# Attention weights prepared behind the last tile, as f16 pairs that stay in SBUF

## The chip, the cores and the metric

The kernel runs on one core of a Trainium2 chip (trn2). What is measured is the time of one execution on the device, in microseconds. The core has five engines with queues of their own: TensorE (PE, matrix products into the eight banks of PSUM), VectorE (DVE), ScalarE (ACT), GpSimd (POOL) and SyncE (SP, which here issues every transfer). They run side by side and wait for one another by semaphores alone, and each queue is worked off in order.

## The reference

A decoder block over x of 4 x 1024 rows and 512 columns in float32, with a context of 4 x 64 rows. Cut to what matters (biases and the scaling are left out):

```
x = x + mixer(layernorm(x))        # in_proj, causal grouped convolution, gate, layernorm, fc, cproj, out_w
x = x + xattn(layernorm(x), ctx)   # q = x Wq + bq, k = ctx Wk + bk, v = ctx Wv + bv; 8 heads of 64
                                   # softmax(q k^T) v Wo + bo, with a mask
x = x + moe(layernorm(x))          # 8 experts by the largest logit, capacity 512, one shared matrix We
```

For each batch the query projection and the keys can be folded into one matrix M = Wq k^T (512 x 8 heads x 64 keys), the query bias and the keys into a row of score biases (hbias), and the values and the output projection into VW = v Wo per head. The attention stage then needs, for each row of x, one product with M, a softmax and one product with VW.

## The kernel before

Nearly all products are made of f16 pairs: a float32 value is split into its f16 rounding (hi) and the f16 of what is left (lo), and `product3` (lines 61 to 70) issues hi·hi, hi·lo and lo·hi into one bank. The lines 67 to 69 of the profile are these three. A split takes one ACT instruction (hi) and one DVE instruction (lo).

The work has three stages. Every engine's queue runs them one behind the other.

- **Preparation** (`prep_*`, lines 338 to 652). SP loads the context, Wk, the small vectors, Wv, Wq, fc, Wo and the convolution's weights into raw buffers. TensorE makes, in float32 products, k (lines 415 to 422), v (424 to 428), hbias (430 to 434), M (436 to 441) and VW (443 to 448). ACT and DVE split each result of M and VW into pairs, and SP stores the pairs to DRAM (`m_dram`, `vw_dram`, lines 365 and 369), since the place that they need in SBUF is still that of the mixer's weights. The f16 splits of fc and the convolution stand between these evacuations in the ACT and DVE queues. Then come the loads of out_w, cproj, x and in_w. FC_B, FC_G and OUT_B are bias rows of the mixer (lines 450 to 481), and four W2 products fold cproj and out_w (lines 484 to 497). Transposes of the first tile of x stand between them. POOL computes the difference of two convolution taps (line 404), which is split too.
- **Eight tiles of 512 rows** (`a_*`, lines 683 to 1082): per tile eight groups of input projection, convolution and gate, then fc, the layernorm's statistics, the out_w and W2 products and the residual. POOL keeps running sums of h and of its square over the eight groups (`hsum`, `qsum`, lines 1046 to 1054), starting at group 0 from a buffer of zeros. Behind the convolutions of the last tile SP loads the stored pairs of M and VW from DRAM into the places of in_w and of the convolution's and fc's weights.
- **Attention and experts** (`b_*`, lines 1155 to 1480): a software pipeline of 32 blocks of 128 rows. In step k block k-4 has its score product (`S_AT`), block k-6 its probabilities transposed and multiplied with VW (`PV_AT`), k-7 and k-8 the experts. Each engine's queue has all of a step's parts in a fixed order. DVE's stage begins with the mask (line 1371); POOL's first sum and score bias (lines 1342, 1330) wait for it.

Of the kernel before, what the change touches and what calls it, by code (L numbers as in the profile page):

```python
# [13 lines left out]
P = 128  # L14
B, S, D = 4, 1024, 512
I = 1024
# [28 lines left out]
PROB_SCALE = 2.0 ** 12  # L45

# [26 lines left out]
def bass_decoder_kernel(  # L73
# [7 lines left out]
    m_dram = nc.dram_tensor("m_scratch", (B, P, 2, KD, HEADS * KEYS), F16).ap()  # L81
    vw_dram = nc.dram_tensor("vw_scratch", (B, P, 2, PAIRS, D), F16).ap()

    top = ExitStack()
    with top:
# [11 lines left out]
        hbias = sb("hbias", [P, B, HEADS * KEYS])  # L97
        masku = sb("masku", [P, NSUB, KEYS], mybir.dt.uint8)
        tri = sb("tri", [P, P], BF16)
        ones_b = sb("ones_b", [P, P], BF16)  # L100
# [16 lines left out]
        fc_w = conv_fc_w[:, 2 * GROUPS * TAPS * P:].rearrange("p (t k n) -> p t k n", t=2, k=KI)  # L117
        m_w = in_w[:, :, :, :].rearrange("p t k n -> p (t k n)").rearrange(
# [14 lines left out]
        zero = mb("zero", [P, TILE])  # L133
# [24 lines left out]

        m_landed, vw_landed = [[sem(f"{n}_landed_first"), sem(f"{n}_landed_rest")] for n in ("m", "vw")]
# [60 lines left out]
        def residual(pool, t, half):  # L220
            for s in range(SUBS):
# [7 lines left out]
        raw0 = pb("raw0", [P, (KD - 1) * 2 * I])  # L229
        raw1 = pb("raw1", [P, 4 * KD * D])  # L230

        kbd = xs[:, 0, :, :].rearrange("p c (b n) -> p c b n", b=B)
        vbd = w2[:, :, :, :].rearrange("p t k n -> p (t k n)").bitcast(F32).rearrange(
            "p (c b n) -> p c b n", c=PAIRS, b=B)
        raw2 = xs[:, 1, :, :].rearrange("p s d -> p (s d)")
        ctx = xn[:, 0:2, :].rearrange("p s d -> p (s d)").rearrange("p (k n) -> p k n", k=KD)
        VW_SLOTS = 4
        vw_stage = xT[:, :, :, :].rearrange("p t k n -> p (t k) n").rearrange("p (s t) n -> p s t n", s=VW_SLOTS)
# [10 lines left out]
        raw_in = [raw0[:, k * 2 * I:(k + 1) * 2 * I] for k in range(KD - 1)] + [raw2]  # L250
        raw_conv = raw0[:, 0:GROUPS * TAPS * P]
        raw_fc_half = [r.rearrange("p (k n) -> p k n", n=MID) for r in (raw0[:, GROUPS * TAPS * P:], raw2)]
        raw_fc = [raw_fc_half[k // (KI // 2)][:, k % (KI // 2), :] for k in range(KI)]
        wk_r, wv_r, wq_r, wo_r = [raw1[:, n * KD * D:(n + 1) * KD * D].rearrange("p (k n) -> p k n", k=KD)
                                  for n in range(4)]

        m_stage = [raw1[:, n * KD * D:(n + 1) * KD * D].bitcast(F16).rearrange(
            "p (b t n) -> p b t n", b=B, t=2) for n in range(2)]
# [5 lines left out]
        names = ["small", "k0", "k1", "wv", "wq", "wo", "in0", "in1", "conv", "fc", "outw", "cproj"]  # L264
# [11 lines left out]
        m_stored = [sem(f"m_stored{n}") for n in range(2)]  # L276
        vw_stored = [sem(f"vw_stored{n}") for n in range(VW_SLOTS)]

        K_JOB, V_JOB, HB_JOB, M_JOB = 0, KD, 2 * KD, 2 * KD + PAIRS  # L280
        VW_JOB = M_JOB + KD * PAIRS

        FC_B_JOB, FC_B_COL_JOB, FC_G_JOB, OUT_B_JOB, FC_G_COL_JOB = [VW_JOB + B * PAIRS + n for n in range(5)]
# [9 lines left out]
        FC_PIECE, CONV_PIECE = 0, FC_N  # L293
        CONV_D_PIECE = FC_N + CONV_N
        OUT_PIECE = CONV_D_PIECE + 1
        CPROJ_PIECE = OUT_PIECE + OUT_N
        CPROJ_N = 4
        IN_PIECE = CPROJ_PIECE + CPROJ_N
# [3 lines left out]
        def piece(n):  # L302

            if n < CONV_PIECE:
                k = n
                return fc_w[:, 0, k, :], fc_w[:, 1, k, :], raw_fc[k], g256[:, k:k + 1]
            if n == CONV_D_PIECE:
                hi, lo = [conv_d[:, t, :, :, :].rearrange("p g k o -> p (g k o)") for t in range(2)]
                return hi, lo, raw_conv_d, W_SCALE
            if n < OUT_PIECE:  # L310
                q = n - CONV_PIECE
                hi, lo = [conv_w[:, t, 4 * q:4 * q + 4, :, :].rearrange("p g k o -> p (g k o)") for t in range(2)]
                return hi, lo, raw_conv[:, q * CONV_PIECE_SIZE:(q + 1) * CONV_PIECE_SIZE], W_SCALE
            if CPROJ_PIECE <= n < IN_PIECE:
                q = slice((n - CPROJ_PIECE) * KI // CPROJ_N, (n - CPROJ_PIECE + 1) * KI // CPROJ_N)
                hi, lo = [cproj[:, t, q, :].rearrange("p k n -> p (k n)") for t in range(2)]
                return hi, lo, raw_cproj[:, q, :].rearrange("p k n -> p (k n)"), W_SCALE
            if n < IN_PIECE:
                q = n - OUT_PIECE
                hi, lo = [out_w[:, t, 4 * q:4 * q + 4, :].rearrange("p k n -> p (k n)") for t in range(2)]  # L320
                return hi, lo, raw_out[:, 4 * q:4 * q + 4, :].rearrange("p k n -> p (k n)"), W_SCALE
            k = n - IN_PIECE
            return in_w[:, 0, k, :], in_w[:, 1, k, :], raw_in[k], W_SCALE

        def m_out(n):

            m, c = n // PAIRS, n % PAIRS
            return m_stage[m % 2][:, :, :, c * P:(c + 1) * P]

        def vw_out(n):  # L330
            return vw_stage[:, n % VW_SLOTS, :, :]

# [5 lines left out]
        def prep_sp(sp):  # L338
            kn = "(k p) n -> p k n"
            for n in range(2):  # L340
                q = slice(2 * n, 2 * n + 2)
                sp.dma_start(ctx[:, q, :], ctxT.rearrange(kn, p=P)[:, q, :]).then_inc(landed[f"k{n}"], 16)
                sp.dma_start(wk_r[:, q, :], Wk.rearrange(kn, p=P)[:, q, :]).then_inc(landed[f"k{n}"], 16)
# [10 lines left out]
            sp.dma_start(wv_r, Wv.rearrange(kn, p=P)).then_inc(landed["wv"], 16)  # L354
            sp.dma_start(wq_r, WqT.rearrange(kn, p=P)).then_inc(landed["wq"], 16)
# [3 lines left out]
            sp.dma_start(wo_r, Wo.rearrange(kn, p=P)).then_inc(landed["wo"], 16)  # L359
# [6 lines left out]
            out_raw = out_wT.rearrange(kn, p=P)  # L366
            for n in range(B * PAIRS):
                sp.wait_ge(p_evac, VW_JOB + n + 1)
                sp.dma_start(vw_dram[n // PAIRS, :, :, n % PAIRS, :], vw_out(n)).then_inc(vw_stored[n % VW_SLOTS], 16)
                if n == 1:  # L370

                    sp.wait_ge(m_stored[0], 16 * B * KD // 2)
                    sp.wait_ge(m_stored[1], 16 * B * KD // 2)
                if n in (1, 7):
                    q = slice(0, KI // 2) if n == 1 else slice(KI // 2, KI)
                    sp.dma_start(raw_out[:, q, :], out_raw[:, q, :]).then_inc(landed["outw"], 16)

            sp.dma_start(raw_cproj, cproj_w.rearrange(kn, p=P)).then_inc(landed["cproj"], 16)

            sp.dma_start(xs[:, 0, :, :], x_v[0, 0]).then_inc(x_landed[0], 16)  # L380

            sp.wait_ge(p_whi, OUT_PIECE)
            sp.wait_ge(p_wlo, OUT_PIECE)
# [1184 lines left out]
```

## Time and profile before

| | us |
|---|---|
| median of 3 runs | 1357.63 (1356.92 to 1359.75) |
| profiled execution | 1360.81 |
| its span | 1359.0 |
| PE, products | 1312.6 (97%) |
| DVE | 825.3 (61%) |
| ACT | 547.1 (40%) |
| POOL | 492.4 (36%) |

The profile is of one execution. Times are microseconds from the start of its span. PEld is TensorE's loading of weights, beside its products. The time in square brackets behind a row of the timeline is how long the engine stood idle before it and what ended that. The products are pipelined: one of 512 columns is shown with 0.38 us, but the next begins 0.22 us later. The granted clock is a share of TensorE's 2.4 GHz.

### The profile page before, as it was taken

The numbers are of one execution on the slowest core, as the hardware profiler recorded it, in microseconds if no ns is written. First come the engines' busy times: TensorE is split into PE (matmuls) and PEld (weight loads), VectorE is DVE, ScalarE is ACT, GpSimd is POOL, SyncE is SP. The second block draws the span as 40 slices with busy tenths as digits, with TensorE's granted clock in tenths as the row PEclk, the third lists the DMA queues.
The fourth block names the chain that finished last, engine by engine and source line by source line (L and its number), as shares of the span: only waits on it lengthen the run. The fifth ranks groups of instructions, "written<-read, shape, count | busy, mean of one in ns | idle before, by whom it ended". The sixth has DMA issues, their size and how long they took to land. (4 is left out here: it accounts for less than half of the span.)

```text
span 1359.0 us, 20836 instructions
## 1 busy us (share of the span) xinstructions
PE 1312.6 (97%) x7112; PEld 690.9 (51%) x7112; DVE 825.3 (61%) x2012; ACT 547.1 (40%) x1375; POOL 492.4 (36%) x509
## 2 busy tenths in 40 slices
PE   8789999999999999999999999999997999999997
PEld 5234554555555555455555445545553555555553
DVE  5865752863564385266358437527635888888875
ACT  1544431432343243143234224314324666666652
POOL 1002430340241043034124203403405677777764
PEclk9999999999999999999999999999998999999999
DMA  8780001000100100100010010010322121111111
GB/s 289 222 298 31 1 1 63 1 1 1 63 1 0 63 1 1 38 26 0 1 62 1 0 63 1 1 38 25 156 93 102 32 62 48 60 48 59 49 40 40
DMA packets 33280, 70.73 MB, mean 52 GB/s; under 512 B 4016, under 2 KB 12976, under 8 KB 30256
## 3 DMA queue, kind: packets, MB, share of 16 engines
q1 hardware_dynamic: 33200, 69.65, 14.8%
q8 instruction: 51, 0.84, 0.3%
q14 instruction: 29, 0.24, 0.1%
HBM read 44.48 MB, written 25.17 MB: 51 GB/s over the span
## 5 line engine op out<-in xcount | busy, mean ns | idle before, releaser
L67 PE MATMUL bank<-xT,in_w 128*128 128x512 f16 x512 | 194.0, 379 | 1.8 <-DVE xT L209 1.7
L69 PE MATMUL bank<-xT,in_w 128*128 128x512 f16 x512 | 194.0, 379 | 0.0
L68 PE MATMUL bank<-xT,in_w 128*128 128x512 f16 x512 | 194.0, 379 | 0.0
L1051 POOL TENSOR_TENSOR hsum<-hsum,hh 128x512 f32<-128x512 f32 x56 | 71.4, 1274 | 208.8 <-DVE hh L950 208.8
L1046 POOL TENSOR_TENSOR hsum<-zero,hh 128x512 f32<-128x512 f32 x8 | 10.2, 1272 | 354.7 <-DVE hh L950 354.7
L954 DVE SCALAR_TENSOR_TENSOR hT<-hh,hT 128x512 f16<-128x512 f32 x64 | 77.4, 1209 | 44.5 <-ACT hT L876 44.5
L67 PE MATMUL bank<-hT,conv_fc_w 128*128 128x512 f16 x256 | 97.0, 379 | 0.0
L68 PE MATMUL bank<-hT,conv_fc_w 128*128 128x512 f16 x256 | 97.0, 379 | 0.0
L69 PE MATMUL bank<-hT,conv_fc_w 128*128 128x512 f16 x256 | 97.0, 379 | 0.0
L67 PE MATMUL bank<-out_w,hT 128*128 128x512 f16 x256 | 97.0, 379 | 0.0
L68 PE MATMUL bank<-out_w,hT 128*128 128x512 f16 x256 | 97.0, 379 | 0.0
L69 PE MATMUL bank<-out_w,hT 128*128 128x512 f16 x256 | 97.0, 379 | 0.0
L1296 ACT ACTIVATE ex<-sc,mx 128x64 f32<-128x64 f32 x256 | 85.4, 334 | 27.5 <-DVE mx L1425 27.3
L1054 POOL TENSOR_TENSOR qsum<-qsum,sq 128x512 f32<-128x512 f32 x56 | 96.3, 1719 | 0.0
L876 ACT ACTIVATE hT<-hh 128x512 f16<-128x512 f32 x64 | 40.3, 630 | 138.4 <-DVE hh L950 138.4
L854 ACT ACTIVATE cv<-bank 128x512 f16<-128x512 f32 x64 | 37.3, 583 | 142.3 <-PE bank L69 142.3
L997 DVE SCALAR_TENSOR_TENSOR xs<-bank,xs 128x512 f32<-128x512 f32 x32 | 22.1, 692 | 97.1 <-PE bank L69 97.1
L69 PEld LDWEIGHTS bank<-xT,in_w 128*128 128x128 f16 x512 | 50.1, 98 | 60.4
L67 PEld LDWEIGHTS bank<-xT,in_w 128*128 128x128 f16 x512 | 50.1, 98 | 57.6 <-issue 2.5
L68 PEld LDWEIGHTS bank<-xT,in_w 128*128 128x128 f16 x512 | 50.1, 98 | 55.1
L67 PE MATMUL bank<-cv,conv_fc_w 128*128 128x257 f16 (+1 forms) x256 | 69.6, 272 | 1.1 <-DVE tails L929 1.1
L69 PE MATMUL bank<-cv,conv_fc_w 128*128 128x257 f16 (+1 forms) x256 | 69.9, 273 | 0.0
(233 smaller groups left out, 3185.4 us busy)
## 6 DMA issues: line engine op xcount, KB each, us to landing
xs<-in_x_dram SPq DMA_DIRECT2D x8, 1024.0 KB, 5.3
x_scratch<-xs SPq DMA_DIRECT2D x8, 1024.0 KB, 3.9
out_dram<-xs SPq DMA_DIRECT2D x32, 256.0 KB, 2.0
xs<-x_scratch SPq DMA_DIRECT2D x24, 256.0 KB, 3.1
m_scratch<-raw SPq DMA_DIRECT2D x16, 256.0 KB, 2.8
vw_scratch<-xT SPq DMA_DIRECT2D x16, 256.0 KB, 3.7
in_w<-m_scratch SPq DMA_DIRECT2D x4, 1024.0 KB, 7.0
conv_fc_w<-vw_scratch SPq DMA_DIRECT2D x4, 1024.0 KB, 7.0
```

Of the source, the lines that this page charges most:

```text
L67: pe.matmul(out, l_hi, r_hi, start=start and n == 0, stop=False)
L68: pe.matmul(out, l_hi, r_lo, start=False, stop=False)
L69: mm = pe.matmul(out, l_lo, r_hi, start=False, stop=stop and n == last)
L854: act.activation(cv[:, g % 2, 0:2, HALO:HALO + HALF], bank[0][:, :].rearrange("p (i q) -> p q i", q=2), ACT.Copy, scale=P_SCALE / (W_SCALE ...
L876: act.activation(hT[:, 0, q, :], hh[:, q % 2, :], ACT.Copy, scale=H_SCALE / (P_SCALE * W_SCALE)).then_inc(h_hi, 1)
L954: dve.scalar_tensor_tensor(hT[:, 1, g, :], hh[:, g % 2, :], H_SCALE / (P_SCALE * W_SCALE), hT[:, 0, g, :], ALU.mult, ALU.subtract).then_in ...
L997: dve.scalar_tensor_tensor(xs[:, half, s, :], bank[OUT_BANK[s]][:, :], 1.0 / (H_SCALE * W_SCALE), xs[:, half, s, :], ALU.mult, ALU.add).th ...
L1046: pool.tensor_tensor(hsum[:, :], zero[:, :], hh[:, 0, :], ALU.add).then_inc(h_sum, 1)
L1051: pool.tensor_tensor(hsum[:, :], hsum[:, :], hh[:, g % 2, :], ALU.add).then_inc(h_sum, 1)
L1054: pool.tensor_tensor(qsum[:, :], qsum[:, :], sq[:, g % 2, :], ALU.add).then_inc(q_sum, 1)
L1296: e = act.activation(ex[:, (k - S_AT) % 4, h, :], sc[:, q, h, :], ACT.Exp, scale=-1.0, bias=mx[:, q, h:h + 1], accum_out=su[:, q, h:h + 1])
```

## The change

- The preparation holds no attention work any more: no loads of the context, Wk, Wv, Wq and Wo ahead of the first tile, no products of K, V, hbias, M and VW, no stores to DRAM. SP's order becomes the small loads, fc, out_w, cproj, convolution, x, in_w. The splits of the convolution stand behind those of cproj. The splits of fc, which stood between the evacuations of M, come first.
- The context, Wk and Wv are loaded behind the first tile's x, into a new buffer `stage`. In the last tile ACT splits them behind the last convolution, DVE behind the third part of m (ahead of the third part of xT). Wq and Wo are loaded into the place of in_w when the last input projection is done, and split at the end of the tile, in front of DVE's output sums. We is loaded there too.
- Behind the last tile TensorE makes K, V, hbias and M as products of f16 pairs. ACT evacuates K and V (`kt`), copies them in two half-height pieces into block-diagonal buffers and DVE makes the low parts. M's pairs are written to where the attention stage reads them; there is no trip through DRAM.
- VW is made inside the attention stage by `context_weights`, which stands on TensorE, ACT and DVE at the head of step 6, behind the score products of the first two blocks. The first transpose of probabilities waits for all 16 evacuations.
- To make room, `tb` and `mm_s` take the buffers of `gate` and `sq`, `dif` and `q2b` take `tmp2`'s, and POOL's running sums begin at group 1 with the sum of groups 0 and 1, without the zeros.

Taken out of the preparation, the first products and SP's stores:

```diff
-            for k in range(KD):
-                if k % 2 == 0:
-                    pe.wait_ge(landed[f"k{k // 2}"], 32)
-                for m in range(KD):
-                    mm = pe.matmul(slot(K_JOB + m)[:, 0:B * KEYS], wk_r[:, k, m * P:(m + 1) * P], ctx[:, k, :],
-                                   start=(k == 0), stop=(k == KD - 1))
...
-            for m in range(KD):
-
-                sp.wait_ge(p_evac, M_JOB + PAIRS * (m + 1))
-                for b in range(B):
-                    sp.dma_start(m_dram[b, :, :, m, :], m_stage[m % 2][:, b, :, :]).then_inc(m_stored[m % 2], 16)
```

The order of the splits on ACT in the preparation; DVE's is the same:

```diff
+            for k in range(FC_N):
+                split(FC_PIECE + k)
             act.activation(cb16[:, 0, :], cproj_bv, ACT.Copy, scale=W_SCALE).then_inc(p_cb, 1)
             act.wait_ge(landed["outw"], 32)
             for n in range(OUT_N):
...
             for n in range(CPROJ_N):
                 split(CPROJ_PIECE + n)
+            act.wait_ge(landed["conv"], 16)
+            for n in range(CONV_N):
+                split(CONV_PIECE + n)
+            act.wait_ge(p_dif, 1)
+            split(CONV_D_PIECE)
```

SP in the last tile:

```diff
             sp.wait_ge(ipg, TILES * GROUPS)
-            sp.dma_start(m_w[:, 0], m_dram[0]).then_inc(m_landed[0], 16)
...
+            sp.dma_start(wq_raw, WqT.rearrange(kn, p=P)).then_inc(landed["wq"], 16)
+            sp.dma_start(wo_raw, Wo.rearrange(kn, p=P)).then_inc(landed["wo"], 16)
```

TensorE behind the last tile (the bias rows and M follow in the same form):

```diff
+            for job, w, piece_n in ((K_JOB, wk16, 1), (V_JOB, wv16, 2)):
+                pe.wait_ge(p_wlo, PIECES + piece_n + 1)
+                for m in range(KD):
+                    product3(pe, slot(job + m)[:, 0:B * KEYS],
+                             [(w[:, 0, k, m * P:(m + 1) * P], w[:, 1, k, m * P:(m + 1) * P],
+                               ctx16[:, 0, k, :], ctx16[:, 1, k, :]) for k in range(KD)]).then_inc(p_job, 1)
```

ACT behind the last tile, the evacuation of K and V:

```diff
+                    act.activation(kt[:, m % 2, :], att_bank(job + m)[:, 0:B * KEYS], ACT.Identity,
+                                   bias=bkv16[:, n, m:m + 1], scale=scale).then_inc(p_evac, 1)
+                    act.wait_ge(p_evac, job + m + 1)
+                    for q in range(2):
+                        r = slice(64 * q, 64 * q + 64)
+                        ins = act.activation(bd[r, 0, m, :, r], kt[r, m % 2, :].rearrange("p (b n) -> p b n", b=B),
+                                             ACT.Copy)
+                    ins.then_inc(p_hi, 1)
```

TensorE in the attention stage:

```diff
                 if real(p):
                     if isinstance(b, int) and p == 0:
-                        a_over(pe)
+                        pe.wait_ge(p_evac, ALL_JOBS)
                     pe.wait_ge(pr_done, p + 1)
...
+            def context_weights(pe):
+                pe.wait_ge(p_wlo, PIECES + 5)
+                pe.wait_ge(kv_lo, 2 * KD)
+                for n in range(B * PAIRS):
+                    b, c = n // PAIRS, n % PAIRS
+                    pe.wait_ge(p_evac, VW_JOB + max(n - 6, 0))
+                    product3(pe, vw_bank(n)[:, :],
+                             [(vbd[:, 0, c, b, :], vbd[:, 1, c, b, :], wo16[:, 0, c, :], wo16[:, 1, c, :])])\
+                        .then_inc(p_job, 1)
```

## Rows read from the trace of the kernel before

**Rows 1.** The page, busy time: us, share of the span, instructions.
```profile
PE 1312.6 (97%) x7112; PEld 690.9 (51%) x7112; DVE 825.3 (61%) x2012; ACT 547.1 (40%) x1375; POOL 492.4 (36%) x509
```
**Rows 2.** Windows by stage: length, busy time per engine, granted clock, DMA share, GB/s.
```profile
0.00:114.70 114.70, 92.80 (x313) 47.13 (x314) 77.78 (x104) 51.18 (x67) 10.98 (x14) 0.97 0.71 244
114.70:1024.20 909.50, 908.20 (x4832) 478.11 (x4833) 486.28 (x998) 297.70 (x578) 244.84 (x184) 1.00 0.07 27
1024.20:1051.10 26.90, 17.14 (x77) 8.08 (x75) 13.65 (x32) 13.65 (x56) 16.93 (x17) 0.89 0.38 129
```
**Rows 3.** Timeline of TensorE, preparation: start, length, line, operation, count, idle before.
```profile
5.35 10.04 PE L419 MATMUL bank<-xn,raw 128*128 128x256 f32 x32 [5.35 <-DMA raw<-in_Wk_dram]
...
71.33 3.60 PE L453 MATMUL bank<-xs,vec 128*128 128x512 f32 x8
...
114.68 0.38 PE L67 MATMUL bank<-xT,in_w 128*128 128x512 f16 x1 [1.66 <-DVE xT L209]
```
**Rows 4.** Timeline of SP, the issue of loads in the preparation.
```profile
2.79 0.47 SPq L345 DMA_DIRECT2D vec<-in_conv_b_dram  x1
...
8.99 0.43 SPq L354 DMA_DIRECT2D raw<-in_Wv_dram  x1
...
15.85 2.72 SPq L360 DMA_DIRECT2D raw<-in_conv_wT_dram  x1
```
**Rows 5.** DMA issues: count, KB each, median us from issue to landing.
```profile
raw<-in_conv_wT_dram SPq DMA_DIRECT2D x1, 2048.0 KB, 16.7
...
raw<-in_Wv_dram SPq DMA_DIRECT2D x1, 1024.0 KB, 7.6
```
**Rows 6.** Timeline of the preparation's later half, DVE and ACT.
```profile
80.48 2.28 DVE L573 SCALAR_TENSOR_TENSOR out_w<-raw,out_w 128x2048 f16<-128x2048 f32 x1
...
88.44 4.63 DVE L573 SCALAR_TENSOR_TENSOR raw<-raw 128x1024 f16<-128x1024 f32 x4 [5.07 <-ACT raw L508]
...
97.68 2.93 ACT L187 ACTIVATE xn<-xs,nb,rs 128x512 f32<-128x512 f32 x4
```
**Rows 7.** Timeline around POOL's difference of taps, and VW's evacuation: DVE, then POOL.
```profile
31.96 5.69 DVE L573 SCALAR_TENSOR_TENSOR conv_fc_w<-raw,g,conv_fc_w 128x512 f16<-128x512 f32 x2
...
39.97 1.40 DVE L573 SCALAR_TENSOR_TENSOR conv_fc_w<-raw,g,conv_fc_w 128x512 f16<-128x512 f32 x2
...
53.25 2.48 DVE L608 SCALAR_TENSOR_TENSOR xT<-bank,xT 128x512 f16<-128x512 f32 x4
...
32.58 4.52 POOL L404 TENSOR_TENSOR xn<-raw 128x2048 f32<-128x2048 f32 x1 [27.50 <-DMA raw<-in_conv_wT_dram]
```
**Rows 8.** Timeline of the last tile, TensorE and DVE.
```profile
1000.27 0.68 DVE L990 SCALAR_TENSOR_TENSOR mT<-mm_s,mT 128x512 f16<-128x512 f32 x1
...
1008.25 0.60 PE L172 MATMUL bank<-ident,xn 128*128 128x128 f32 x4
...
1016.66 0.69 DVE L997 SCALAR_TENSOR_TENSOR xs<-bank,xs 128x512 f32<-128x512 f32 x1 [6.45 <-PE bank L69]
```
**Rows 9.** Timeline from the last tile's W2 products on, TensorE, then DVE.
```profile
1013.87 0.38 PE L67 MATMUL bank<-w,mT 128*128 128x512 f16 x1
...
1024.23 0.38 PE L67 MATMUL bank<-in_w,xT 128*128 128x512 f16 x1
...
1035.08 1.01 PE L1190 MATMUL bank<-ident,ex 128*128 128x128 f32 x4 [2.39 <-POOL ex L1361]
...
1024.43 0.69 DVE L997 SCALAR_TENSOR_TENSOR xs<-bank,xs 128x512 f32<-128x512 f32 x1 [1.90 <-PE bank L69]
...
1038.19 0.23 DVE L1475 TENSOR_SCALAR rw<-ri,attends 128x8 f32<-128x8 f32 x1
```
**Rows 10.** Groups by line: an ACT evacuation of 256 columns; busy us, mean ns, idle before.
```profile
L871 ACT ACTIVATE q2b<-bank,conv_bs 128x256 f32<-128x256 f32 x64 | 30.2, 472 | 47.1 <-PE bank L69 46.8
```
**Rows 11.** Windows of TensorE behind a wait, columns as in rows 2, one engine.
```profile
1047.00:1051.00 4.00, 0.00 (x0) 0.73 0.00 0
1051.00:1052.00 1.00, 0.86 (x3) 0.50 0.00 0
```

More of the change, by code:

```diff
@@ L262, in bass_decoder_kernel @@
         cproj = raw1[:, 0:KI * D].bitcast(F16).rearrange("p (t k n) -> p t k n", t=2, k=KI)
-        names = ["small", "k0", "k1", "wv", "wq", "wo", "in0", "in1", "conv", "fc", "outw", "cproj"]
+        names = ["small", "in0", "in1", "conv", "fc", "outw", "cproj", "ctx", "wk", "wv", "wq", "wo"]
         landed = {n: sem(f"landed_{n}") for n in names}
@@ L612, in prep_dve @@
+            dve.tensor_scalar(bq16[:, 0, :], bqv, W_SCALE, None, ALU.mult).then_inc(p_vec, 1)
+            dve.wait_ge(p_vec, 6)
+            dve.scalar_tensor_tensor(bq16[:, 1, :], bqv, W_SCALE, bq16[:, 0, :], ALU.mult, ALU.subtract)\
+               .then_inc(p_vec, 1)
+            for k in range(FC_N):
+                split(FC_PIECE + k)
             dve.wait_ge(p_cb, 1)
@@ L627, in prep_dve @@
                 split(CPROJ_PIECE + n)
+            for n in range(CONV_N):
+                split(CONV_PIECE + n)
+            split(CONV_D_PIECE)
             for s in range(SUBS):
@@ new lines, in bass_decoder_kernel, with vw_bank, att_bank, m_out @@
+        K_JOB = JOBS
+        V_JOB, HB_JOB, M_JOB = K_JOB + KD, K_JOB + 2 * KD, K_JOB + 2 * KD + PAIRS
+        VW_JOB = M_JOB + KD * PAIRS
+        ALL_JOBS = VW_JOB + B * PAIRS
+        def vw_bank(n):
+            return bank[(0, 4, 5, 6, 7, 2, 3)[n % 7]]
+        def att_bank(n):
+            return bank[(0, 4, 5, 6, 1, 7, 2, 3)[(n - K_JOB) % 8]]
+        def m_out(n):
+            m, c = n // PAIRS, n % PAIRS
+            return m_w[:, :, :, m, c * P:(c + 1) * P]
+        def att_hi(act, n):
+            name, dst, raw, scale = WEIGHTS[n]
+            act.wait_ge(landed[name], 16)
+            act.activation(dst[:, 0], raw, ACT.Copy, scale=scale).then_inc(p_whi, 1)
@@ L845, in mid_part, with tile @@
                 act.activation(mT[:, 0, m, :], mm_s[:, m % 2, :], ACT.Copy, scale=MID_SCALE).then_inc(mt_hi, 1)
-            def tile(b, half):
+            def tile(b, half, last=False):
                 t = HALVES * b + half
@@ L998, in x1_part, with tile @@
                                          xs[:, half, s, :], ALU.mult, ALU.add).then_inc(x1_done, 1)
-            def tile(b, half):
+            def tile(b, half, last=False):
                 t = HALVES * b + half
@@ L1022, in tile @@
                 mt_lo_part(t, 2)
+                if last:
+                    for n in range(3):
+                        att_lo(dve, n)
                 xt_lo_part(dve, t + 1, 2)
@@ L1025, in tile @@
                 xt_lo_part(dve, t + 1, 3)
+                if last:
+                    for n in (3, 4):
+                        att_lo(dve, n)
                 for s in range(SUBS):
```

396 lines of the change are left out of this document (189 added, 207 removed).

## The prediction

> **What bounds the kernel now.** I read the page's totals first: TensorE's products fill 97% of the span [rows 1]. That mean covers unlike stages, so the busy time by stage came next, the stages cut where TensorE's work changes [rows 2]. In the eight tiles TensorE has products for 908.2 of 909.5 us at a granted clock of 1.00: what DVE, ACT or POOL gain there is worth nothing. In the preparation (to 114.7) it has them for 92.8 us, and loads run at 244 GB/s. At the crossing from the last tile to the attention stage (1024.2 to 1051.1) it has 17.1 us in 26.9. So the change is worth what it takes from the first stage less what it puts into the crossing. The tiles keep their products and their order; the merged buffers and the POOL sums that begin a group later sit behind an engine with work in 99.9% of the stage, so I cost them at nothing. If that cover failed, 1 us per tile would be 8 us.
>
> **The preparation, new order.** Its end is the first input projection, at 114.68, released by DVE's last part of xT [rows 3]. What remains is a chain, and I time it anew.
>
> *Loads.* ctx and Wk go (four issues), so the small loads start some 2.0 us earlier than 2.79, and the first megabyte behind them, fc's first half, takes the place of Wv: issued at 8.99 and landed 7.6 later, 16.6; less 2.0 that is 14.6 [rows 4, 5]. Conv landed at 15.85 + 16.7 = 32.55, 6 MB behind Wv: 2.65 us per MB. So fc is whole at 17.2, out_w at 22.5, cproj at 27.8, conv at 33.1, x at 35.8, in_w at 46.4.
>
> *First product.* FC_B now waits for fc alone: 16 f32 passes, 7.2 us by the row that has 8 in 3.60. TensorE starts unused: its first 32 passes, of half that width, took 10.04 us where the same row's pace makes 7.2 of them, though part of that may have been a wait for Wk's second half. I add 2.9 (bounds 0 and 2.9) [rows 3]: 27.3. DVE copies the row (0.7): 28.0.
>
> *DVE.* Its queue is in order, so out_w's two low parts wait behind that copy: 2 x 2.28 and 0.15, 32.7. cproj's f16 halves overwrite out_w's raw rows, so ACT waits for this and DVE gets its first cproj part at 33.8. Four parts took 4.63 [rows 6].
>
> *POOL in the way.* At 33.1, with conv landed, POOL starts its difference over 2048 columns, 4.52 us. In the trace of before two DVE splits that met it took 5.69 us; two of the same shape took 1.40 later: +4.3, DVE stood still [rows 7]. Here POOL begins while DVE waits for ACT, and holds it until 37.6: cproj's low parts end at 42.2 instead of 38.4.
> The Trainium skill (SBUF — State Buffer, "Who interferes with whom") says that a DVE operation with two SBUF inputs and a POOL operation that reads SBUF exclude each other for a whole instruction, and that issue order decides who stands. By that, POOL would stand instead if conv landed while a split already ran. Rows 7 agree for the order in which POOL has just begun. That other order is the first rival below.
>
> *Rest.* conv's two and the difference's low part, 3 x 2.28 less 0.1 of overlap: 49.0. From the end of cproj's low parts to the first normalise the trace has 97.68 - 93.07 = 4.6 (statistics, factors) [rows 6]: 53.6. From there to the first input projection, 114.68 - 97.68 = 17.0: 70.6. TensorE now stands about 5 us before the third W2 product, and behind a gap of 4 us it ran at 0.50 of full clock, the lower of its levels, 1.2 GHz [rows 11]: W2's third product would take about 2 us more, of which ACT's and DVE's in_w splits hide all but 0.4. **Preparation ends at 71.0 instead of 114.7: 43.7 saved.** Bounds: FC_B at full clock and POOL not in the way, 64 (50.7 saved). Loads at the stage's mean of 244 GB/s [rows 2] instead of 1.05 MB per 2.65 us (396 GB/s) would take 4.3 us per MB, bring conv at some 45 and, with POOL's difference and conv's three splits behind it, the end to 78 (36.7 saved); but that mean holds the pauses between loads. I take the middle chain, since each of its steps has a row of its own form.
>
> **The last tile.** ACT splits ctx, Wk and Wv behind the last convolution, ahead of a wait for the factors. DVE's three low parts (1.2 + 2 x 2.28 = 5.8) stand behind mT's third, done at 1000.95, and push xT's third part, on which the fourth transpose waits at 1008.25, to 1007.4 [rows 8]: 0.8 us of slack is left, so nothing is paid. If the splits took longer, each us beyond 0.8 is paid once. Wq and Wo: ACT is free some 0.6 behind the fourth transpose, 1009.5; one split there, priced as DVE's 2.28, and DVE's two end at 1016.3, ahead of the first output sum at 1016.66. POOL's two clears follow its r2 with nothing queued behind; SP's Wq, Wo and We loads go out on a queue that waits for this tile anyway.
>
> **The crossing.** From 1024.23 [rows 9]:
> 1. K and V: 96 f16 products of 256 columns. 48 of 512 columns took 1024.23 - 1013.87 = 10.36 us, 0.216 each; half the columns, 0.108 (an estimate): 10.4, to 1034.6. ACT's share per job is one evacuation (0.47) and two half-height copies, for which the trace has no form. The evacuation's own 256-column row, 0.47 us, is the nearest; two at about 0.4 give 1.25 per job, beside TensorE's 1.30 [rows 10]. Bounds 0.9 and 2.0.
> 2. The bias rows and M: 12 + 48 products, 13.0, to 1047.6. DVE's part is 2.48 for four, 0.62 beside TensorE's 0.65 [rows 7], so only the last evacuation shows: 1.4, to 1049.0.
> 3. DVE's mask, POOL's first sum and bias, the first two score products and softmaxes follow as they followed the last output sum, whose end was 1025.12. So this chain is 23.9 later, and DVE's second softmax factor, at 1038.42 before, ends at 1062.3.
> 4. ACT and DVE reach the value-output products only behind both softmaxes. TensorE makes its first seven in the wait, then goes at their pace: 16 x 0.62 = 9.9 on DVE, to 1072.2. The first transpose of probabilities waits for all of them: 1072.3, where before it was 1035.08. The 10.4 us of products are hidden in that wait; the 9.9 of evacuation are not.
> **The crossing costs 37.2.** Beyond it the order is as before. Bounds: 34, if the waits that follow the first transpose shrink because POOL is no longer late; 42, if K and V take ACT 2.0 per job (3.7 more) and the products' evacuation 0.69 each (1.1).
>
> **Sum.** -43.7 + 37.2 = -6.5 us. The profiled execution, 1360.8 (span 1359.0 and 1.8 around it), becomes 1354.3. It stands 3.2 above the median of the runs, 1357.63, which becomes 1351. By the bounds: 50.7 - 34 = 16.7 faster to 42 - 36.7 = 5.3 slower.
>
> **Rivals.**
> - *The preparation shrinks more.* Conv lands during a split, or FC_B runs at full clock; the two together end the preparation at 64: -50.7 + 37.2 = -13.5, 1344. For it: by this sum DVE's pause before cproj is 1.1 us long, so a landing 1 us later meets a running split. Against: rows 7 show DVE standing. Chance 0.20.
> - *ACT becomes the bound of the crossing*, slower. Place: the evacuation of K and V, three dependent ACT instructions per job, with the bias rows and M queued behind. ACT ends at 1025.6 + 8a + 2.1 + 8.3 and DVE 0.7 later; it passes TensorE at a = 1.54 and eats the gain at a = 2.4. At a = 3.0 it costs 11.7: +5.2, 1363. For it: the forms are not in the trace, and the first waits for its own end. Against: 0.47 for the nearest row. Chance 0.13.
> - *It moves the time without shortening it.* Loads were under the removed products and show now, half-way to their bound (74.5, 40.2 saved), and the crossing takes 40: -0.2, 1357. For it: DMA engines busy for 0.71 of the stage [rows 2]. Against: in_w, the last load, is due at 46 and used behind 53. Chance 0.13.
>
> **Numbers.** The forecast has 0.54. About 0.2% (2.7 us) is what a measurement of this kernel can tell from none. Faster by more holds the forecast and the first rival, 0.74; within it the third, 0.13; slower the second, 0.13. The range, 1342 to 1360, takes in the first rival and the third, and leaves out the slow one's end.
>
> **What would show it.** Right: the first input projection near 71, with DVE the releaser; a POOL difference beside a stretched cproj split; no TensorE wait in the tiles; 37 us between the last tile's end and the place of the first transpose beyond what it was. Wrong: a wait for a transfer behind 50, TensorE waiting for DVE's xT at the fourth transpose of the last tile, K's evacuation over 1.5 us per job, or tiles longer than 113.7 us.

## The result and the profile after

The changed kernel takes 1355.86 us in the median of 20 runs (1354.18 to 1356.97). The kernel before took 1359.76 beside it (20 runs, 1356.27 to 1361.75). The ratio is 0.9974, with a 95% interval of 0.9967 to 0.9982. In a second series it was 0.9966 (0.9956 to 0.9977). So the change gains 0.26 to 0.34%, some 4 to 5 us. The forecast was a gain of 6.5 us and a time of 1351.

The page's busy time [rows 1]:

```profile
PE 1298.3 (96%) x7180; PEld 683.6 (50%) x7180; DVE 823.7 (61%) x2017; ACT 567.5 (42%) x1408; POOL 474.4 (35%) x492
```

TensorE is busy for 14 us less and the span is 4.9 shorter, so TensorE now stands 9 us longer. The windows by stage: length, busy time per engine, granted clock, DMA share, GB/s [rows 2].

```profile
0.00:72.20 72.20, 44.20 (x177) 20.36 (x178) 47.45 (x56) 33.93 (x35) 9.27 (x10) 0.93 0.56 204
72.20:982.30 910.10, 908.30 (x4833) 478.13 (x4834) 488.89 (x1003) 304.31 (x582) 228.18 (x170) 1.00 0.07 24
982.30:1030.10 47.80, 39.64 (x230) 21.96 (x228) 31.55 (x60) 36.21 (x93) 12.13 (x11) 1.00 0.12 45
```

The preparation shrank from 114.68 to 72.19 us, by 42.49. The tiles have the same work and are 0.5 longer (910.07 against 909.55). The crossing, from the last tile's end to the first transposes of probabilities, grew from 10.85 to 47.80, by 36.95. What follows kept its length. The sum is -4.9 us between the two spans.

TensorE's timeline at the ends of these stages: start, length, line, operation, count, and in brackets the idle time before and its releaser [rows 3, 9].

```profile
17.28 1.19 PE L374 MATMUL bank<-stage,vec 128*128 128x512 f32 x1 [17.28 <-DMA stage<-in_fc_wT_dram]
...
55.42 0.87 PE L171 MATMUL bank<-ident,xn 128*128 128x128 f32 x3 [7.22 <-ACT xn L186]
...
72.19 0.38 PE L70 MATMUL bank<-xT,in_w 128*128 128x512 f16 x1 [1.53 <-DVE xT L208]
...
1007.26 0.39 PE L70 MATMUL bank<-in_w,xT 128*128 128x512 f16 x1 [1.42 <-DVE in_w L1052]
...
1021.09 0.39 PE L70 MATMUL bank<-stage,work 128*128 128x512 f16 x1 [1.96 <-DVE conv_fc_w L1521]
...
1030.06 0.55 PE L1218 MATMUL bank<-ident,ex 128*128 128x128 f32 x3 [2.97 <-DVE conv_fc_w L1521]
...
1046.15 0.61 PE L70 MATMUL bank<-conv_fc_w,prT 128*128 128x512 f16 x1 [4.18 <-DVE prT L1435]
```

Fc is whole at 17.28 (forecast 17.2), and DVE still releases the first input projection. In the crossing TensorE's waits name DVE: its low parts of M at 1007.26 and of the value-output products at 1021.09 and 1030.06, and its scores ahead of the second score product (1.82 us, at 1011.85).

DVE's and POOL's timelines in the preparation, at the two places where the engines meet [rows 6, 7]:

```profile
32.20 8.97 DVE L473 SCALAR_TENSOR_TENSOR raw<-raw 128x1024 f16<-128x1024 f32 x4 [0.58 <-ACT raw L429]
...
32.97 4.85 POOL L359 TENSOR_TENSOR xn<-in_w 128x2048 f32<-128x2048 f32 x1 [31.98 <-DMA in_w<-in_conv_wT_dram]
...
52.02 2.28 DVE L473 SCALAR_TENSOR_TENSOR in_w<-stage,in_w 128x2048 f16<-128x2048 f32 x1
...
50.98 1.03 POOL L215 TENSOR_TENSOR rs<-va,mhalf 128x4 f32<-128x4 f32 x1 [13.17 <-DVE va L202]
52.09 2.28 POOL L217 TENSOR_TENSOR nb<-nm,rs 128x4 f32<-128x4 f32 x1
```

The first meeting cost what was forecast: with POOL's difference of taps beside them, four splits that take 4.63 alone take 8.97. But it came in the other order. The convolution's weights landed while the first split ran; POOL stood for what was left of that split (4.85 us instead of 4.52), and the second split stood for POOL (5.56 us instead of 1.21). The second meeting was not in the forecast. POOL's `nb` is 128 x 4 elements. In the kernel before it came ahead of DVE's split and took 0.20 us:

```profile
97.38 0.20 POOL L218 TENSOR_TENSOR nb<-nm,rs 128x4 f32<-128x4 f32 x1
...
97.61 2.29 DVE L573 SCALAR_TENSOR_TENSOR in_w<-raw,in_w 128x2048 f16<-128x2048 f32 x1 [0.21 <-ACT in_w L508]
```

In the changed kernel it begins 0.07 us behind that split and lasts as long as the split, 2.28. ACT's first normalise waits for it.

ACT and DVE in the crossing, groups by line: busy us, mean ns of one, idle before [rows 10].

```profile
L882 ACT ACTIVATE sq<-bank,bkv 128x256 f32<-128x256 f32 x8 | 3.8, 474 | 12.9 <-PE bank L72 12.7
L887 ACT ACTIVATE conv_d<-sq 64x256 f16<-64x256 f32 x8 | 3.3, 415 | 0.2
...
L1052 DVE SCALAR_TENSOR_TENSOR in_w<-bank,in_w 128x512 f16<-128x512 f32 x16 | 9.8, 682 | 1.7 <-ACT in_w L897 1.7
L1521 DVE SCALAR_TENSOR_TENSOR conv_fc_w<-bank,conv_fc_w 128x512 f16<-128x512 f32 x16 | 9.7, 682 | 0.0
```

A key or value job costs ACT one evacuation of 0.47 and two copies of 0.42, with the gaps 1.37 from start to start. That lies near the forecast's 1.25 and far from the 2.4 of the slower rival. DVE's sixteen parts take 9.7 to 9.8 (forecast 9.9).

### The profile page after: what moved, and what is told of

It reads as the page before. It is cut to its first block and busy times, and to the rows that moved or that the text cites. A ratio compares the mean times of both kernels' runs of the same rounds, so it can differ in the third digit from the quotient of the medians.

```text
span 1354.1 us, 20926 instructions
## 1 busy us (share of the span) xinstructions
PE 1298.3 (96%) x7180; PEld 683.6 (50%) x7180; DVE 823.7 (61%) x2017; ACT 567.5 (42%) x1408; POOL 474.4 (35%) x492
## 5 line engine op out<-in xcount | busy, mean ns | idle before, releaser
L1069 POOL TENSOR_TENSOR hsum<-hh 128x512 f32<-128x512 f32 x8 | 10.2, 1273 | 412.5 <-DVE hh L948 412.5
L1069 POOL TENSOR_TENSOR hsum<-hsum,hh 128x512 f32<-128x512 f32 x48 | 61.1, 1274 | 174.5 <-DVE hh L948 174.5
L952 DVE SCALAR_TENSOR_TENSOR hT<-hh,hT 128x512 f16<-128x512 f32 x64 | 73.9, 1155 | 44.5 <-ACT hT L840 44.5
L818 ACT ACTIVATE work<-bank 128x512 f16<-128x512 f32 x64 | 37.3, 583 | 142.1 <-PE bank L72 142.1
L1074 POOL TENSOR_TENSOR qsum<-qsum,sq 128x512 f32<-128x512 f32 x48 | 82.5, 1720 | 0.0
L70 PE MATMUL bank<-work,conv_fc_w 128*128 128x257 f16 (+1 forms) x256 | 69.7, 272 | 1.7 <-DVE tails L927 1.7
L72 PE MATMUL bank<-work,conv_fc_w 128*128 128x257 f16 (+1 forms) x256 | 70.0, 273 | 0.0
```

Of the source, the lines that this page charges most:

```text
L70: pe.matmul(out, l_hi, r_hi, start=start and n == 0, stop=False)
L72: mm = pe.matmul(out, l_lo, r_hi, start=False, stop=stop and n == last)
L818: act.activation(cv[:, g % 2, 0:2, HALO:HALO + HALF], bank[0][:, :].rearrange("p (i q) -> p q i", q=2), ACT.Copy, scale=P_SCALE / (W_SCALE ...
L952: dve.scalar_tensor_tensor(hT[:, 1, g, :], hh[:, g % 2, :], H_SCALE / (P_SCALE * W_SCALE), hT[:, 0, g, :], ALU.mult, ALU.subtract).then_in ...
L1069: pool.tensor_tensor(hsum[:, :], first_h, hh[:, g % 2, :], ALU.add)\
L1074: pool.tensor_tensor(qsum[:, :], first_q, sq[:, g % 2, :], ALU.add)\
```

## The experiments

What the expectations call transposes of the column maxima are the first transposes of probabilities (L1218). All ratios are against the kernel before on the same chip. Three chips were used; the kernel before took 1360.54, 1360.41 and 1360.91 us on them.

**The changed kernel again**, unaltered.

> The changed kernel once more, unaltered. Theory: the stages are fixed by the program, so this execution has its stages where the first profile of it had them, within 0.3 us each: first input product 72.2 us, end of the last tile 982.3, first column-maximum's transposes of the last block 1030.1, span about 1354, time about 1355.9. Rival: the stage in which loads set the order (the preparation) varies from one execution to the next by 1 us or more, and with it the time; then the first input product lies elsewhere and the rest keeps its lengths.

Measured 1355.57 (12 runs), ratio 0.9966 (0.9956 to 0.9977). The first input projection came at 72.48, the tiles ended at 982.29 and the first transposes came at 1030.09: the theory holds for this pair. But the product of the bias with fc's weights varied over the runs below. It took 8.5 us in the first profile, 8.7 here, and 9.2 to 10.1 in the five profiles below of kernels that do not touch it. Half of the rival is true: the preparation varies, though less at its end than in that product. In the profile where the product ended latest (27.62 against 25.82, the run with the value-output products first), the cproj splits began later and lost less to POOL (8.23 us in all against 8.97), and the first input projection came only 0.5 later.

**The small POOL operation gets its place ahead of DVE's split.**

```diff
             w2_lo(0)
+            dve.wait_ge(nb_done, 1)
             split(IN_PIECE)
```

> One wait added: VectorE's split of the input weights is not issued before POOL has written the norm's bias (nb). Theory: nb, 128 x 4 elements, took 2.28 us in the changed kernel and 0.20 in the kernel before because VectorE's 2.28 us split of two inputs was issued beside it and held POOL off; with the wait nb is 0.2 us again, the first normalise starts at about 52.4 us where it was 54.46, the first input product at about 70.1 where it was 72.19, and the time is about 1353.9, 2.0 below the changed kernel. Rival: the splits of the input weights on VectorE are themselves what ends last, and then they only start 0.3 us later, the first input product stays at 72.2 us or comes 0.3 later, and the time is 1355.9 to 1356.2.

Measured 1353.72, 1.85 below the changed kernel on the same chip; ratio 0.9953 (0.9937 to 0.9968). POOL, DVE and TensorE at that place:

```profile
53.35 0.20 POOL L217 TENSOR_TENSOR nb<-nm,rs 128x4 f32<-128x4 f32 x1
...
53.59 2.29 DVE L473 SCALAR_TENSOR_TENSOR in_w<-stage,in_w 128x2048 f16<-128x2048 f32 x1 [0.22 <-POOL nb L217]
...
71.23 0.38 PE L70 MATMUL bank<-xT,in_w 128*128 128x512 f16 x1 [1.54 <-DVE xT L208]
```

The wait added to DVE costs it 0.22 us and takes 2.08 off POOL. The absolute places were missed by 1.1 us, since the product with fc's weights happened to take 9.5 us in this profile. Counted from the end of the last convolution split, the first input projection comes 2.2 us earlier (22.2 behind it, before 24.4). This is shown: the split stood in `nb`'s way, and `nb` was on the path.

The Trainium skill (SBUF — State Buffer, "Who interferes with whom") says that issue order, and not the shape of an operation, decides which of the two engines stands. The trace agrees, one instruction at a time: POOL's difference stands for the split that already ran and then holds the next one, and DVE's split holds POOL's `nb`.

**The difference of taps on DVE instead of POOL.**

```diff
-            pool.tensor_tensor(raw_conv_d.rearrange("p (g o) -> p g o", o=P), taps[:, :, 0, :], taps[:, :, 1, :],
-                               ALU.subtract).then_inc(p_dif, 1)
...
+            dve.wait_ge(landed["conv"], 16)
...
+            dve.tensor_tensor(raw_conv_d.rearrange("p (g o) -> p g o", o=P), taps[:, :, 0, :], taps[:, :, 1, :],
+                              ALU.subtract).then_inc(p_dif, 1)
             for n in range(CONV_N):
                 split(CONV_PIECE + n)
```

> The difference of the taps is made by VectorE, behind its splits of the cproj weights and ahead of those of the convolution, and no longer by POOL beside the former. Theory: POOL's operation is what held VectorE's split at 8.97 us in place of 4.63, so all four cproj splits take 4.6 us (4.3 us less), and the difference itself costs VectorE about 2.3 us (by its two-input passes over as many elements): the convolution's splits end 2.0 us earlier, the first input product is at about 70.2 us, and the time about 1353.9. Rival: the split of 8.97 us waited for something else (its own operands, or ScalarE), and then VectorE has 2.3 us more to do and the first input product comes at about 74.5 us, the time at 1358.2.

Measured 1354.26, 1.3 below; ratio 0.9963 (0.9948 to 0.9977). DVE's timeline:

```profile
33.67 4.63 DVE L468 SCALAR_TENSOR_TENSOR raw<-raw 128x1024 f16<-128x1024 f32 x4 [0.58 <-ACT raw L424]
38.22 2.28 DVE L504 TENSOR_TENSOR xn<-in_w 128x2048 f32<-128x2048 f32 x1
```

The splits are back at 4.63 and the difference costs DVE 2.28. From the first cproj split to the end of the last convolution split it takes 13.4 us instead of 15.6. So POOL in the way cost what the forecast charged, 4.3, and half of that can be had back. The time gained 1.3 where 2.0 were expected; where the rest went was not traced.

**The value-output products ahead of the score products.**

```diff
-                if k == PV_AT:
+                if k == S_AT:
                     context(eng)
```

> The 16 folded value-output products with their splits are moved from behind the second score product to directly behind the folded query-key matrix, ahead of both score products. Theory (the splits on VectorE and not TensorE set the end, 16 times 0.6 us = 9.7 us, and they only wait for VectorE to have passed the two softmax chains): the splits of the products run on behind those of the matrix, the chain of the first two softmaxes comes behind them, and the first transposes of the column maxima are at about 1028 us where they were at 1030.1: time about 1354.1. Rival (placed behind the score products they are hidden beside the softmaxes, and the whole 10 us becomes visible when they stand ahead): transposes at 1038 to 1040 us, time 1364 to 1366.

Measured 1352.33, 3.2 below; ratio 0.9946 (0.9927 to 0.9965). TensorE's timeline, both ends of the stretch:

```profile
1007.69 0.38 PE L70 MATMUL bank<-stage,work 128*128 128x512 f16 x1 [1.50 <-DVE in_w L1052]
...
1026.82 0.46 PE L1218 MATMUL bank<-ident,ex 128*128 128x128 f32 x2 [2.39 <-POOL ex L1398]
```

The crossing is 44.23 us long instead of 47.80. The rival falls. The products were never paid in full; they lie beside their evacuation wherever they are put. At this place nothing delays either: 48 products take 10.5 us without a wait, and DVE's parts run beside them. Behind the softmaxes, TensorE had made seven of sixteen and stood until DVE came. The gain is larger than the theory's 1.8: the theory had put the first softmaxes' chain behind the parts, but TensorE made the first score product beside the last of them, from 1018.05.

**The kernel before again**, unaltered.

> The kernel before once more, unaltered, for the step that tied the sum to the profiled execution: its 20 timed executions lie 5.5 us apart (1356.3 to 1361.8), those of the changed kernel 2.8. Theory: the executions differ in the preparation alone, where the first products run at either level of TensorE's clock; this profile has its first input product elsewhere than 114.68 us, by up to 3 us, while the tiles (909.5 us) and everything from the first transposes of the column maxima on (307.9 us) keep their lengths within 0.3. Rival: the tiles or the last part vary, and then one of those lengths is off by 1 us or more.

Measured 1360.03, ratio to itself 0.9994 (0.9982 to 1.0006). Its profiled execution took 1357.90; the one behind the forecast took 1360.81. TensorE, POOL and ACT in its preparation:

```profile
112.36 0.38 PE L67 MATMUL bank<-xT,in_w 128*128 128x512 f16 x1 [1.67 <-DVE xT L209]
...
34.27 4.52 POOL L404 TENSOR_TENSOR xn<-raw 128x2048 f32<-128x2048 f32 x1 [29.20 <-DMA raw<-in_conv_wT_dram]
...
40.77 2.06 ACT L518 ACTIVATE raw<-bank 128x512 f16<-128x512 f32 x4 [0.34 <-DMA m_scratch<-raw]
```

The row that the last one stands against, in the profile behind the forecast:

```profile
45.44 2.07 ACT L518 ACTIVATE raw<-bank 128x512 f16<-128x512 f32 x4 [5.19 <-DMA m_scratch<-raw]
```

The preparation is 2.32 us shorter here than in [rows 3]. The convolution's weights landed 1.7 us later, so POOL's difference began later and caught other splits. ACT, ahead of M's fourth quarter, waits until M's second has been stored from the same buffer: 0.34 us here, 5.19 there. The two hang together: in [rows 7] the stretched split stands in front of DVE's low parts of M's second quarter, which end at 40.0, and here they end at 36.0. The tiles are 909.61 (909.55). The theory missed one part: from the second value product to the end (the 307.9 meant there) this execution is 1.0 shorter, 0.7 of it in that product itself (4.24 us against 4.98). So one execution of the kernel before says where its time goes to 2 or 3 us, not better. How much of that 4 us reaches the end of the preparation is known for this pair alone (2.32).

**A third of the products in the crossing.**

```diff
-                    product3(pe, slot(job + m)[:, 0:B * KEYS],
+                    product1(pe, slot(job + m)[:, 0:B * KEYS],
```

The same in the bias rows, M and the value-output products.

> In the crossing alone, every product of keys, values, bias rows, folded query-key matrix and folded value-output products keeps only its first term (high half by high half); the two cross terms are left out, so TensorE has a third of the 33.7 us of products. Theory (the evacuations bound the crossing: ScalarE 1.37 us for each of eight key and value jobs, then VectorE 0.61 us for each of 16 pieces of the matrix and of 16 value-output pieces): score 0 starts at about 1005.5 to 1006 us where it was 1007.26, the first transposes of the column maxima at about 1028.5 where they were 1030.06, time about 1354.3. Rival (TensorE's products bound the crossing, and the folding costs what its matmuls cost): the crossing shrinks by the 22 us of products left out, less some waits, by 15 us or more, time at or under 1341.

Measured 1357.11, 1.3 to 1.5 above the changed kernel's two medians; ratio 0.9973 (0.9962 to 0.9984). TensorE, and windows of the crossing:

```profile
1006.45 0.61 PE L70 MATMUL bank<-in_w,xT 128*128 128x512 f16 x1 [4.17 <-DVE in_w L1060]
...
1030.83 0.48 PE L1226 MATMUL bank<-ident,ex 128*128 128x128 f32 x1 [3.58 <-DVE conv_fc_w L1529]
```

```profile
982.50:993.00 10.50, 6.78 (x40) 3.83 (x38) 5.95 (x14) 9.35 (x22) 0.20 (x1) 0.77 0.53 201
993.00:1007.00 14.00, 8.03 (x15) 1.64 (x16) 11.73 (x21) 12.27 (x24) 0.00 (x0) 0.50 0.00 0
1020.00:1030.00 10.00, 5.38 (x9) 0.93 (x9) 9.32 (x17) 8.36 (x20) 2.33 (x3) 0.50 0.00 0
```

The rival falls: 22 us of products less gain nothing. ACT and DVE bound the crossing, and the first score product starts only 0.8 us earlier. The theory missed what came then. TensorE stood 3.5 us before the bias rows, and the granted clock went to 0.50, the lower level of 1.2 GHz. The first score product took 5.3 us instead of 2.8. So the products left out had cost nothing; with them the clock had stayed at 1.00 (the changed kernel has 1.00 in the same windows). From the tiles' end to the first value product this profile takes 54.0 us, the changed kernel's two 52.6. That the kernel became slower as a whole is likely, not shown: the medians are of different chips, and the intervals of the ratios overlap.

**Three edits together**: the wait for `nb`, the difference on DVE, the value-output products first.

> Three edits of the first runs together: the wait for the norm's bias ahead of VectorE's split of the input weights (1.85 us below the unaltered changed kernel in the median), the difference of taps on VectorE (1.3 below), the value-output products ahead of the score products (3.2 below). Theory: they lie in different stretches and add, 6.4 us: first input product at 68.6 to 69.0 us, first transposes of the column maxima at 1023.5, time about 1349.2. Rival: the first two share a bound, TensorE's transposes and the folded output product behind the first normalise at the lower clock, so that of their 3.2 us only some 2 remain: time about 1350.5.

Measured 1348.85; ratio 0.9914 (0.9900 to 0.9928). The first input projection came at 68.11 and the first transposes of probabilities at 1022.64. The theory holds, both places 0.5 to 0.9 earlier than expected: the single gains, 6.4 us, add to 6.7.

**Small products ahead of the first one.**

```diff
             o = slot(FC_B_JOB)
+            pe.wait_ge(p_const, 2)
+            for _ in range(56):
+                pe.matmul(o[:, 0:P], ones16[:, :], ones16[:, :], start=True, stop=True)
+            pe.wait_ge(landed["fc"], 32)
```

> TensorE is given 56 small matmuls (128 columns, result not used) ahead of the product of the bias with fc's weights, while it waits for those weights. Theory: that product's 16 matmuls took 8.5 to 10.1 us in five executions because the first of them ran at about twice the duration of the last (1.1 us against 0.46); with TensorE busy before, they take about 7.4 us, the chain behind (VectorE's splits) moves up by 1.0 to 2.5 us, the first input product comes at about 71.0 us, the time at 1354.7 and the spread of the executions is smaller. Rival: the small matmuls run on past the landing of the weights at 17.3 us, or the matmul's duration is set by its f32 operand and not by the clock: no change or up to 1 us slower.

Measured 1353.40, 2.2 below the changed kernel's second median (of another chip); ratio 0.9945 (0.9931 to 0.9960). Groups of TensorE up to the end of that product:

```profile
L377 PE MATMUL bank<-stage,vec 128*128 128x512 f32 x16 | 7.1, 596 | 0.0
L374 PE MATMUL bank<-ones 128*128 128x128 f16 x56 | 6.1, 312 | 11.9 <-DMA bo_row<-in_bo_dram 11.9
```

The sixteen take 7.1 us instead of 8.5, the pace of [rows 3] (8 in 3.60). The small products ran 0.5 us past the landing of the weights, and the gain came all the same. The first input projection came at 70.54 (expected 71.0). The executions are not closer together: six runs spread over 2.0 us, the changed kernel's twelve over 2.1. This decides the forecast's question about the surcharge on the first product: it is real, 1.4 us in the profile of the result and up to 3.0 in others, and not a wait for a load. The trace of the kernel before says the same of the 2.9 that the forecast took from it: the first 13 of the 32 passes of K start 0.43 us apart (the first two 0.59), the last ones 0.22, without a pause, so Wk's second half was not waited for.

**The three edits with 50 small products.**

> The three edits together (1348.9 us) and, before the product of the bias with fc's weights, 50 small matmuls on TensorE (the single edit, with 56, gave 2.2). Theory: VectorE's chain of splits starts behind that product, so the gain adds whole: the product ends at 24.4 to 24.9 us where it ended at 26.7, the first input product comes at about 66.3 us, time about 1346.8. Rival: with the waits of VectorE gone, the landing of the cproj and convolution weights (27.8 and 33.1 us) or ScalarE's high halves end last, and less than 1 us of it remains: 1348.

Measured 1346.36; ratio 0.9896 (0.9880 to 0.9912). The first input projection came at 65.91 (expected 66.3). The theory holds.

**60 more small products ahead of the first normalise.**

```diff
                 if m == 1:
+                    for _ in range(60):
+                        pe.matmul(job_bank(W2_JOB + 2)[:, 0:P], ones16[:, :], ones16[:, :], start=True, stop=True)
                     pe.wait_ge(p_evac, W2_JOB + 1)
```

> As the run with 50 small matmuls, and 60 more of them while TensorE waits for the first normalise. Theory: in the three edits together TensorE stood 3.9 us ahead of the first transposes, and the 24 matmuls behind them took 6.9 us where 24 take 5.3 at the higher clock; kept busy it takes 5.3, and the first input product comes up to 1.6 us earlier than in the run without them, 64.7 to 66 us, time 1345.2 to 1346.5. Rival: in this stretch VectorE's and ScalarE's splits of the input weights end last (VectorE's waits for ScalarE are 1.2 us each there), so the shorter products only wait longer: no change, 1346.8.

Measured 1346.80, no gain; ratio 0.9893 (0.9876 to 0.9911). TensorE's timeline:

```profile
58.17 0.30 PE L171 MATMUL bank<-ident,xn 128*128 128x128 f32 x1 [1.51 <-DVE xT L208]
...
66.89 0.38 PE L70 MATMUL bank<-xT,in_w 128*128 128x512 f16 x1 [1.67 <-DVE xT L208]
```

The rival holds. The 24 products behind the normalise took 5.35 us instead of 6.3, and TensorE then waits 1.51 us for DVE's part of xT, where it had not waited. (The loads landed 1.0 us later in this profile, so its places are 1.0 late throughout. Counted from the end of the product with fc's weights, the first input projection comes 41.44 us behind it in both runs.)

**All of it, and the split of the experts' weights moved.**

```diff
             def context_weights(act):
...
+                split_weights()
...
                     dve.tensor_reduce(mx[:, q, :], sc[:, q, :, :], AX.X, ALU.min).then_inc(mx_done, 1)
+                    if isinstance(b, int) and s == 0:
+                        split_weights()
```

> As the last, and the split of the experts' weights (ScalarE 1.9 us, VectorE 2.3 to 2.5 us) is moved from behind the third score product to ScalarE's and VectorE's idle time beside the first softmax (2.1 and 2.8 us). Theory: the second value product waited 4.3 us for the low half of its weights (prT), which VectorE wrote behind that split; it now waits about 2 us less, and the time falls by 1.5 to 2.5 us, to about 1344. Rival: that wait is set by the third normalise or by the score chain, or the two engines give it back in the first softmax: no change, 1346.

Measured 1340.65 (1340.04 to 1341.65); ratio 0.9855 (0.9836 to 0.9873). This version beats both kernels. DVE's and TensorE's timelines:

```profile
1015.40 2.28 DVE L1422 SCALAR_TENSOR_TENSOR we_w<-we_raw,we_w 128x2048 f16<-128x2048 f32 x1
...
1032.61 0.39 PE L70 MATMUL bank<-conv_fc_w,prT 128*128 128x512 f16 x1 [0.67 <-DVE prT L1445]
```

The same places in the run with 50 small products:

```profile
1032.62 2.46 DVE L1417 SCALAR_TENSOR_TENSOR we_w<-we_raw,we_w 128x2048 f16<-128x2048 f32 x1 [2.04 <-ACT we_w L1299]
...
1035.84 0.61 PE L70 MATMUL bank<-conv_fc_w,prT 128*128 128x512 f16 x1 [4.34 <-DVE prT L1438]
```

The split now lies in DVE's wait for the first exponentials. The second value product waits 0.67 us where it waited 4.34, and starts 3.2 us earlier. With the wait gone it also takes 2.8 us instead of 4.4: the granted clock from the wait to its end is 1.00, and was 0.80 in the run with 50 small products. The gain, 5.7 to 6.2 us on the two runs before it, is more than twice the theory's, which had only the wait. From the third value product to the last one the lead over the run with 50 small products is 3.8 us, between the spans 4.9. The last 1.2 come at the very end: there the run with 50 small products has a granted clock of 0.76 (1330 to 1337 us), and this one has 1.00 at the same place. The edit does not touch that place, so whether other executions share the difference is open.

## Why the prediction came out as it did, step by step

**Right.** The order of the preparation's end (loads, bias product, out_w, cproj with POOL in the way, convolution, normalise, xT), each place within 1.7 us: convolution splits done at 47.78 (49.0), first input projection at 72.19 (71.0). The bias product and DVE's chain behind it were 1.2 to 1.7 early, since the surcharge of 2.9 was 1.4 in this execution. The last tile's splits cost nothing: its fourth transpose waits for nothing. The crossing is 36.95 (37.2), with its parts: K and V done 10.5 behind the tile (10.4), the first score product at 25.0 (24.8), the value-output products paced by DVE. Part of that is luck: steps 1 and 2 let TensorE's products set the pace, and in the run with a third of them the evacuations still take 24.0 of these 25.0 us. Two sums happened to lie within 1 us of each other.

The slower rival is refuted by ACT's 1.37 per job. The third rival's time, 1357, is nearer to the measured one than the forecast's, by accident: behind 33 us no engine waits for a load in the preparation, which ends at 72.2 and not at 74.5, and the crossing takes 37.0 and not 40. The rival of the shrinking preparation had its condition met and failed all the same: the convolution's weights landed while a split ran (32.97, in the split begun at 32.20), POOL stood for that split alone (4.85 us instead of 4.52), and then the next split stood for POOL. In three of the other profiles POOL had begun 0.15 to 0.8 us ahead of the splits, as forecast, and the four took 8.2 to 8.9: the order changed the cost by less than 1 us. Its other half, the bias product at full pace, came only with small products added.

**Wrong, by size.** The time is 4.8 us above the forecast, and the gain between the medians is 3.9 us where 6.5 were forecast.
- *"It stands 3.2 above the median of the runs, 1357.63, which becomes 1351."* This step carries 3.2 of the 4.8. It took the profiled execution's surplus over three runs for a constant of the kernel and carried it into the changed one. Beside 20 runs of the kernel before that surplus is 1.05, since three runs had given a median 2.1 too low, and the changed kernel's profiled execution (1355.91) has none. Of the gain that is missing, 2.6, this surplus is 1.05; the other 1.6 are in the stages. The preparation of before differs by 2.3 us between two profiles, and its runs spread over 5.5 us, those of the changed kernel over 2.8.
- *"From the end of cproj's low parts to the first normalise the trace has ... 4.6 (statistics, factors)."* In the new order it took 6.7, 47.78 to 54.46. In the trace of before no DVE split was issued beside `nb`. The forecast named POOL and DVE as excluding each other, but looked for it at the large operation alone. With the wait, `nb` is back at 0.20 and 1.85 us of the time come back.
- *"The merged buffers and the POOL sums that begin a group later sit behind an engine with work in 99.9% of the stage, so I cost them at nothing."* The tiles are 909.8 to 910.3 us in eleven profiles with this order, 909.55 and 909.61 in two of before. By the forecast's own sign (tiles longer than 113.7 us) it failed: 113.76 on the mean. TensorE's waits for DVE's tails sum to 1.7 to 1.9 us in the eleven, where they were 1.1 and 1.2. Before and after, from the page:

```profile
L67 PE MATMUL bank<-cv,conv_fc_w 128*128 128x257 f16 (+1 forms) x256 | 69.6, 272 | 1.1 <-DVE tails L929 1.1
...
L70 PE MATMUL bank<-work,conv_fc_w 128*128 128x257 f16 (+1 forms) x256 | 69.7, 272 | 1.7 <-DVE tails L927 1.7
```

Which of the two edits does it was not tried, so the cause of these 0.5 us stays open.

These make 3.2, 2.1 and 0.5. The earlier bias product with DVE's chain (1.2) and the crossing (0.25) give some of it back, and the end of xT and the last part add 0.4.

## What to carry to other kernels

When work is put in a new order, look at the smallest POOL operation on the path as closely as at the largest: a two-input operation that DVE issues just ahead of it can make it ten times as long, and a wait of 0.2 us on DVE mends that. In this crossing, work made by one engine and evacuated by others cost the longer of the two; put such work where neither has anything else to do, and test what bounds it by leaving products out before any are optimised. Before a forecast is tied to one profile, ask how far its stages move between executions: this kernel's early loads and stores moved it by more than half of what the change was worth.
